# Pairing the x products of two batches in a LoRA-conditioned mixture-of-experts layer

## The chip, the cores and the metric

The kernel runs on one core of a Trainium2 chip. The metric is the time of the program on the device in microseconds; the median of several runs counts. All arithmetic is in float32.

## The reference

For 8 batches of 256 tokens with 1024 channels, x is passed through a low-rank adapter (rank 16, one of 8 adapters, chosen by batch), then through a mixture of 8 experts (top 2, softmax over the two logits), and added to x:

```python
B_sel, A_sel = B[adapter_ids], A[adapter_ids]
Bx = einsum('bnr' <- 'bni,bri')            # x times B of the batch's adapter, rank 16
h  = einsum('bno' <- 'bnr,bor') of Bx, A_sel
gate_logits = h @ gate_w                   # 8 experts
top_vals, top_idx = top_k(gate_logits, 2)
w_e = onehot(top_idx) weighted by softmax(top_vals)
out = x + sum over e of w_e[e] * (h @ expert_w[e])
```

## The kernel before

The kernel never forms h. It multiplies each expert's weights by all eight adapters' A first (M = A times W, rank rows), which does not depend on x, and then applies to each batch a product with only 128 contracted rows (8 experts by 16 ranks).

**Steps.** There are 16 steps, one for each expert and half of the output columns. In a step `experts_product` makes K = 8 products of a 128x128 part of A with a 128x512 part of the expert's weights, summed in one of the four banks of `ps_P`. In the trace each float32 product is two matmul instructions, so a step has 16 rows of L506. VectorE (`even_adapters`) and ScalarE (`odd_adapters`) copy the results from `ps_P` to `M_sb` in lines 141 (whole rows) and 146 (half rows); from step 4 on an even step waits for the copies of two steps before.

**Batches.** Between the steps TensorE does small work for the batches. `BxT_product(b)` multiplies x of batch b by the B of its adapter (staged by POOL in `BG_now`): 8 products of 32 output rows, four side by side in the array (`tile_position`), into `ps_B[b % 2]`. It comes after step b + 3 (`x_after`, FIRST_X = 3). ScalarE copies the result to `BxT` (`copy_BxT`). In the next step, behind the first two expert products, `Bx_transposes(b)` turns it back into the upper half of `ps_B[b % 2]`. VectorE's `route(b)` reduces it to `Bx`, computes the gate's logits, the top 2 and the weights in 17 counted operations (`routed`), with one exponential from ScalarE (`exps`), and writes `G`, the weighted Bx of all experts. One step later `g_transposes(b)` turns G into the lower half of `ps_B[b % 2]`, and ScalarE copies it to `GT` (`copy_GT`).

**Finals.** `final(v)` makes 4 products (8 rows of L566) of GT of batch v % 8 with `M_now`, ScalarE's copy of the M of the batch's adapter (`stage_M`), and VectorE adds the result to x (`add`, line 446). Finals 0 to 4 run after steps 10 to 14, the other eleven after step 15.

**Order.** Each engine's order is written out by hand as a loop over the steps. A step of TensorE is: two expert products, the Bx transposes, the g transposes, six expert products, the x product, the early final. An iteration of ScalarE is: the BxT copy, the `ps_P` copies, the GT copy, the exponential, M_now for the early final, a store. One of VectorE is: the `ps_P` copies, the adds, the route. SP issues the weights of each step in two halves into eight slots (a slot is filled again when its matmuls are done) and x of batch b behind the weights of step b + 3. POOL only stages `BG_now`.

Of the kernel before, what the change touches and what calls it, by code (L numbers as in the profile page):

```python
# [5 lines left out]
P = 128  # L6
# [9 lines left out]
ROUTE_OPS = 17  # L16
GAP_OP = 7
WARM_UP = 5
SLOTS = 8
FIRST_X = 3  # L20
FIRST_FINAL = 10
EARLY = 5
M_BUFFERS = 4
# [4 lines left out]
def adaln_ffn(nc, x_dram, ids, A_dram, B_cols, gate_dram, W_dram, AG_dram, out_dram):  # L28
    _, NB, C, S = x_dram.shape
# [17 lines left out]
    with ExitStack() as ctx:  # L47
        def sb(name, shape, dt=F32):
            return ctx.enter_context(nc.sbuf_tensor(name, shape, dt))
# [28 lines left out]
        M_now = [sb(f"M_now{n}", [P, N]) for n in range(M_BUFFERS)]  # L78

        x_keep = sb("x_keep", [P, NB, C, S])  # L80
        BxT = sb("BxT", [P, S])
        Bx = [sb(f"Bx{q}", [P, J, R]) for q in range(2)]
        top = sb("top", [P, J, LANES8])
        top_no = sb("top_no", [P, J, LANES8], U32)
# [68 lines left out]

        def x_after(step):
            b = step - FIRST_X
            return b if 0 <= b < NB else None

        def final_after(step):
# [84 lines left out]
        @block.scalar  # L243
        def _(act):
            act.dma_start(gate_sb[:], gate_dram).then_inc(gate_landed, DMA)
            act.dma_start(ids_sb[:], ids.rearrange("(a b) -> a b", a=1).to_broadcast([P, NB])).then_inc(ids_landed, DMA)

            def odd_adapters(pair, part):
                if part is whole:
                    act.wait_ge(W_used, 4 * pair + 4)  # L250
                else:
                    act.wait_ge(odd_rows, 2 * pair + 1)
                    act.wait_ge(even_rows, 2 * pair + 1)
                for j in range(PAIRS):
                    last = part(nc.scalar.copy, pair, j, 1)
                last.then_inc(odd_rows, 1)

            def odd_adapters_after(step):
                if step >= 1:
                    odd_adapters((step - 1) // 2, whole if step % 2 else first_half)  # L260

            def copy_BxT(b):
                act.wait_ge(BxT_done, b * QUADS + QUADS)
                nc.scalar.copy(BxT[:], ps_B[b % 2][:, 0:S]).then_inc(BxT_copied, 1)  # L264

            def exps(b):
                act.wait_ge(routed, b * ROUTE_OPS + GAP_OP)
                nc.scalar.activation(exp_gap[:], gap[:], ACT.Exp).then_inc(exp_done, 1)  # L268

            def copy_GT(b):  # L270
                act.wait_ge(GT_done, b + 1)
                nc.scalar.copy(GT[:, b, :], ps_B[b % 2][:, 0:S]).then_inc(GT_copied, 1)

            def stage_M(v):
                b, blk = v % NB, v // NB
                a = act.value_load(ids_sb[0:1, b:b + 1], min_val=0, max_val=NA - 1)  # L276
                if v >= M_BUFFERS:
                    act.wait_ge(F_done, (v - M_BUFFERS + 1) * FB)
                nc.scalar.copy(M_now[v % M_BUFFERS][:], M_sb[:, bass.ds(a + blk * NA, 1), :].rearrange("p b n -> p (b n)")  # L279
                               ).then_inc(M_staged, 1)  # L280

            act.wait_ge(AG_done, QUADS)
            nc.scalar.copy(AG_parts[:], ps_X[1][:, 0:P]).then_inc(AG_copied, 1)
            act.wait_ge(AG_folded, 1)
            nc.scalar.copy(AG_rows[0:E, :], ps_X[0][0:E, 0:P]).then_inc(AG_rows_copied, 1)
            act.wait_ge(AG_rows_copied, 1)
            act.dma_start(AG_dram, AG_rows[0:E, :]).then_inc(AG_stored, DMA)
            act.wait_ge(AG_stored, DMA)
            act.dma_start(AG_all[:].rearrange("p e n -> p (e n)"),
                          AG_dram.rearrange("(o e) n -> o (e n)", o=1).to_broadcast([P, E * P])).then_inc(AG_landed, DMA)  # L290
            act.wait_ge(ids_landed, DMA)
            for step in range(STEPS):
                b = x_after(step - 1)
                if b is not None:
                    copy_BxT(b)
                odd_adapters_after(step - 1)
                turned = x_after(step - 2)
                if turned is not None:
                    copy_GT(turned)
                if b is not None:  # L300
                    exps(b)
                v = final_after(step)
                if v is not None:
                    if v == 0:
                        act.wait_ge(odd_rows, E)
                        act.wait_ge(even_rows, E)
                    stage_M(v)
                    if v >= 1:
                        act.wait_ge(F_added, v * FB)
                        store(act, v - 1, 0)  # L310

            pair = STEPS // 2 - 1
            act.wait_ge(W_used, 4 * pair + 2)
            for j in range(PAIRS):
                last = whole(nc.scalar.copy, pair, j, 1)
            last.then_inc(odd_rows, 1)
            for v in range(EARLY, NB):
                stage_M(v)
            act.wait_ge(F_added, EARLY * FB)
            store(act, EARLY - 1, 0)  # L320
            act.wait_ge(W_used, 4 * pair + 4)
            for j in range(PAIRS // 2, PAIRS):
                last = whole(nc.scalar.copy, pair, j, 0)
            last.then_inc(last_wholes[1], 1)
            act.wait_ge(odd_rows, 2 * pair + 1)
            for j in range(PAIRS // 2, PAIRS):
                first_half(nc.scalar.copy, pair, j, 1)
            act.wait_ge(last_wholes[1], 1)
            for j in range(PAIRS // 2, PAIRS):
                last = first_half(nc.scalar.copy, pair, j, 0)  # L330
            last.then_inc(odd_rows, 1)
            act.wait_ge(odd_rows, STEPS)
            act.wait_ge(even_rows, STEPS)
            for v in range(NB, 2 * NB):
                stage_M(v)
                if EARLY <= v - 4 < NB:
                    act.wait_ge(F_added, (v - 3) * FB)
                    store(act, v - 4, 0)

        @block.vector  # L340
        def _(dve):
# [27 lines left out]
            def route(b):  # L369
                q = b % 2  # L370
# [6 lines left out]
                def steps_done():  # L377
                    dve.wait_ge(routed, b * ROUTE_OPS + n[0])
# [38 lines left out]
                steps_done()  # L417
                step(nc.vector.tensor_tensor(w_e[:], hot[:, :, 0, :], hot[:, :, 1, :], ALU.add))
                steps_done()
                for j in range(J):  # L420
                    last = nc.vector.tensor_tensor(G[q][:, j, :, :],
                                                   Bx[q][:, j, 0:R].unsqueeze(1).to_broadcast([P, E, R]),
                                                   w_e[:, j, :].unsqueeze(2).to_broadcast([P, E, R]), ALU.mult)
# [38 lines left out]
            for step in range(STEPS):  # L462
                even_adapters_after(step - 1)
                v = final_after(step - 1)
                if v is not None:
                    add(v)
                b = x_after(step - 1)
                if b is not None:
                    route(b)

# [17 lines left out]
        def _(pe):  # L488
# [22 lines left out]
            def BxT_product(b):  # L511
                q = b % 2
                pe.wait_ge(BG_staged, b + 1)
                pe.wait_ge(x_landed[b], DMA)
                if b >= 2:
                    pe.wait_ge(GT_copied, b - 1)
                for c in range(C):
                    n = c % QUADS
                    part = nc.tensor.matmul(ps_B[q][n * Q:(n + 1) * Q, 0:S], BG_now[q][:, c, :], x_keep[:, b, c, :],  # L519
                                            start=(c < QUADS), stop=(c >= C - QUADS), tile_position=(0, n * Q))  # L520
                    if c >= C - QUADS:
                        part.then_inc(BxT_done, 1)

            def Bx_transposes(b):
                q = b % 2
                pe.wait_ge(BxT_copied, b + 1)
                for j in range(J):
                    last = nc.tensor.transpose(ps_B[q][:, BX_AT + j * P:BX_AT + (j + 1) * P],  # L528
                                               BxT[:, j * P:(j + 1) * P], ident[:])
                last.then_inc(Bx_done, 1)  # L530

            def g_transposes(b):
# [57 lines left out]
            for step in range(STEPS):  # L590
                if step == 1:
                    pe.wait_ge(A_swapped, 2)
                if step >= BANKS and step % 2 == 0:
                    pe.wait_ge(odd_rows, step - 2)
                    pe.wait_ge(even_rows, step - 2)
                b = x_after(step - 1)
                experts_product(step, 0, 2)
                if b is not None:
                    Bx_transposes(b)
                turned = x_after(step - 2)  # L600
                if turned is not None:
                    g_transposes(turned)
                experts_product(step, 2, K)
# [1 line left out]
                    gate_product()  # L605
                if step == 1:
                    gate_fold()
                b = x_after(step)
                if b is not None:
                    BxT_product(b)  # L610
                v = final_after(step)
                if v is not None:
# [35 lines left out]
```

## Time and profile before

| | |
|---|---|
| median of 3 runs | 165.19 us (165.11, 165.19, 166.47) |
| the profiled execution, in all | 166.24 us |
| its span, first to last instruction | 164.1 us |
| TensorE busy | 157.2 us, 96% of the span |
| VectorE busy | 92.4 us, 56% |
| ScalarE busy | 57.0 us, 35% |
| mean granted TensorE clock | 0.999 of 2.4 GHz |
| moved by DMA | 52.05 MB, mean 317 GB/s |

The profiled execution is one of several, and its span is the time between its first and last instruction; the rest of its time lies around the span. Busy times of TensorE are modelled at their ends, so what a group of matmuls costs is read from the start of its first to the start of the next group. In the trace PE is TensorE's matmuls, PEld its weight loads, DVE is VectorE, ACT ScalarE, SP and POOL the queues of those names.

### The profile page before, as it was taken

What the parts mean: (1) busy time and instruction counts of PE and PEld (TensorE: products, weight loads), DVE (VectorE), ACT (ScalarE), POOL (GpSimd) and SP (SyncE); (2) the same over time, 40 slices, a digit from 0 to 9 for tenths busy, and PEclk for the clock granted to TensorE, in tenths of its full rate; (3) what the DMA queues carried; (4) which work ended last, traced back from release to release, by engine and by line L of the source; (5) the groups of instructions that cost most, each with busy time, mean ns of one, the idle gap of its engine ahead of it and who ended that gap; (6) DMA issues with size and microseconds to landing.
All of it is one profiled execution on the core that took longest, in us unless ns stands there. A gap on an engine that the chain in (4) does not pass through costs nothing.

```text
span 164.1 us, 1817 instructions
## 1 busy us (share of the span) xinstructions
PE 157.2 (96%) x572; PEld 81.9 (50%) x572; DVE 92.4 (56%) x262; ACT 57.0 (35%) x109; POOL 4.2 (3%) x21
## 2 busy tenths in 40 slices
PE   6699999999999999999999999999999999989991
PEld 5244434434353544444443555464646464778880
DVE  0030051516867786777777694795308830699772
ACT  3000001906070615152433434268007572655300
POOL 4000100000000000000000000000000000000000
PEclk9999999999999999999999999999999999999999
DMA  4899999999999999999999999794110303009986
GB/s 106 318 430 413 427 425 416 418 416 427 421 419 421 421 421 415 425 415 429 421 417 417 419 427 393 222 391 194 60 68 0 132 0 128 0 38 403 388 323 256
DMA packets 9816, 52.05 MB, mean 317 GB/s; under 512 B 1352, under 2 KB 1872, under 8 KB 4944
## 3 DMA queue, kind: packets, MB, share of 16 engines
q1 hardware_dynamic: 8208, 47.19, 71.1%
q10 hardware_dynamic: 1600, 4.76, 7.3%
q8 instruction: 4, 0.07, 0.2%
q14 instruction: 4, 0.03, 0.1%
HBM read 43.55 MB, written 8.39 MB: 317 GB/s over the span
## 4 chain that ended last, share of the span: by engine, by line
PE 91%; DVE 3%; DMA 3%; issue 0%; ACT 0%; ACTq 0%; SPq 0%; DVEq 0%
PE ps_P L506 70%; PE ps_X L566 7%; PE ps_B L519 5%; PE ps_P L566 4%; DMA W_sb<-W_dram 3%; PE ps_B L566 2%; DVE M_sb L146 2%; PE ps_B L528 1%; PE ps_B L536 1%; DVE M_sb L141 1%; DVE x_keep L446 0%; ACT M_now L279 0%; PE ps_X L578 0%; ACTq L276 0%; SPq L181 0%
## 5 line engine op out<-in xcount | busy, mean ns | idle before, releaser
L506 PE MATMUL ps_P<-W_sb,A_T 128*128 128x512 f32 x256 | 117.1, 606 | 1.4 <-DMA W_sb<-W_dram 1.4
L506 PEld LDWEIGHTS ps_P<-W_sb,A_T 128*128 128x128 f32 x256 | 47.9, 193 | 56.4 <-issue 55.6
L141 DVE COPY M_sb<-ps_P 32x512 f32<-32x512 f32 x30 | 20.6, 686 | 31.0 <-PE ps_P L506 30.7
L141 ACT COPY M_sb<-ps_P 32x512 f32<-32x512 f32 x34 | 19.6, 577 | 22.9 <-PE ps_P L506 17.4
L146 DVE COPY M_sb<-ps_P 16x512 f32<-16x512 f32 x32 | 22.0, 686 | 5.9 <-ACT M_sb L141 5.3
L146 ACT COPY M_sb<-ps_P 16x512 f32<-16x512 f32 x32 | 18.5, 577 | 2.0 <-DVE x_keep L446 1.6
L566 PE MATMUL ps_X<-GT,M_now 128*128 128x256 f32 x64 | 15.2, 381 | 0.0
L446 DVE TENSOR_TENSOR x_keep<-x_keep,ps_X 128x512 f32<-128x512 f32 x16 | 10.7, 685 | 6.6 <-PE ps_X L566 6.5
L566 PEld LDWEIGHTS ps_X<-GT,M_now 128*128 128x128 f32 x64 | 12.1, 190 | 3.7 <-issue 2.1
L264 ACT COPY BxT<-ps_B 128x256 f32<-128x256 f32 x8 | 3.0, 372 | 29.9 <-PE ps_B L519 29.9
L279 ACT COPY M_now<-M_sb 128x512 f32 x16 | 9.7, 617 | 6.7 <-PE ps_P L566 2.8
L566 PE MATMUL ps_P<-GT,M_now 128*128 128x256 f32 x40 | 9.4, 382 | 0.5 <-ACT M_now L279 0.5
L519 PE MATMUL ps_B<-x_keep,BG_now 128*32 128x256 f32 x128 | 8.6, 385 | 0.0
L566 PEld LDWEIGHTS ps_P<-GT,M_now 128*128 128x128 f32 x40 | 7.5, 190 | 1.8 <-ACT M_now L279 0.9
L519 PEld LDWEIGHTS ps_B<-x_keep,BG_now 128*32 128x32 f32 x128 | 3.3, 109 | 7.4 <-issue 6.1
L387 DVE TENSOR_TENSOR AG_Bx<-AG_all,Bx 128x256 f32<-128x256 f32 x8 | 3.4, 426 | 6.4 <-DVE Bx L384 5.4
L446 DVE TENSOR_TENSOR x_keep<-x_keep,ps_P 128x512 f32<-128x512 f32 x9 | 5.9, 683 | 0.9 <-PE ps_P L566 0.9
L353 DVE COPY A_T<-A_T 128x512 f32<-128x512 f32 x2 | 0.8, 424 | 9.1 <-DMA A_T<-A_dram 9.1
L268 ACT ACTIVATE exp_gap<-gap 128x2 f32<-128x2 f32 x8 | 1.6, 204 | 12.0 <-DVE gap L397 12.0
L566 PE MATMUL ps_B<-GT,M_now 128*128 128x256 f32 x24 | 5.7, 379 | 0.0
L384 DVE TENSOR_REDUCE Bx<-ps_B 128x32 f32<-128x128 f32 x8 | 2.3, 291 | 5.5 <-PE ps_B L528 5.5
L566 PEld LDWEIGHTS ps_B<-GT,M_now 128*128 128x128 f32 x24 | 4.6, 190 | 1.0 <-issue 0.5
(47 smaller groups left out, 55.9 us busy)
## 6 DMA issues: line engine op xcount, KB each, us to landing
W_sb<-W_dram SPq DMA_DIRECT2D x30, 1024.0 KB, 20.1
x_keep<-x_dram SPq DMA_DIRECT2D x8, 1024.0 KB, 25.0
out_dram<-x_keep ACTq DMA_DIRECT2D x8, 512.0 KB, 2.8
out_dram<-x_keep SPq DMA_DIRECT2D x7, 512.0 KB, 2.9
W_sb<-W_dram SPq DMA_DIRECT2D x3, 512.0 KB, 6.7
W_sb<-W_dram SPq DMA_DIRECT2D x2, 256.0 KB, 4.4
BT_sb<-B_cols_dram SPq DMA_DIRECT2D x1, 512.0 KB, 11.9
AG_all<-AG_rows_dram ACTq DMA_DIRECT2D x1, 512.0 KB, 9.0
```

Source lines behind the costliest of these rows:

```text
L141: return copy(M_sb[Q * i:Q * i + Q, blk * NA + 2 * j + odd_adapter, :], ps_P[Q * j:Q * j + Q, n, :])
L146: return copy(M_sb[Q * i:Q * i + R, blk * NA + 2 * j + odd_adapter, :], ps_P[Q * j:Q * j + R, n, :])
L264: nc.scalar.copy(BxT[:], ps_B[b % 2][:, 0:S]).then_inc(BxT_copied, 1)
L279: nc.scalar.copy(M_now[v % M_BUFFERS][:], M_sb[:, bass.ds(a + blk * NA, 1), :].rearrange("p b n -> p (b n)")).then_inc(M_staged, 1)
L384: step(nc.vector.tensor_reduce(Bx[q][:], parts[:, :, 0:R, :], mybir.AxisListType.X, ALU.add))
L387: step(nc.vector.tensor_tensor(AG_Bx[:], AG_all[:, :, bass.ds(a * R, R)].unsqueeze(1) .to_broadcast([P, J, E, R]), Bx[q][:].unsqueeze(2).t ...
L446: nc.vector.tensor_tensor(kept, kept, F_banks(v)[g], ALU.add).then_inc(F_added, 1)
L506: ins = nc.tensor.matmul(ps_P[:, n, :], A_T[step % 2][:, kk, :], W_sb[slot][:, k, :], start=(kk == 0), stop=(kk == K - 1))
L519: part = nc.tensor.matmul(ps_B[q][n * Q:(n + 1) * Q, 0:S], BG_now[q][:, c, :], x_keep[:, b, c, :], start=(c < QUADS), stop=(c >= C - QUADS ...
L528: last = nc.tensor.transpose(ps_B[q][:, BX_AT + j * P:BX_AT + (j + 1) * P], BxT[:, j * P:(j + 1) * P], ident[:])
L536: last = nc.tensor.transpose(ps_B[q][:, j * P:(j + 1) * P], G[q][:, j, :, :].rearrange("p e r -> p (e r)"), ident[:])
L566: last = nc.tensor.matmul(out, M_now[v % M_BUFFERS][:, cc * P:(cc + 1) * P], GT[:, b, :], start=True, stop=True)
```

## The change

The x products of two batches run one behind the other after every second step, steps 4, 6, 8 and 10 (`pair_after`), instead of one batch after each of steps 3 to 10. `BxT` becomes two buffers. ScalarE copies both results, and TensorE makes the Bx transposes of both batches in the following step. The routing stays at one batch a step, in iteration b + 5 instead of b + 4 (`routed_in`), and the g transposes and GT copies move with it, to step b + 6. So batch 7 is routed in iteration 12 and its g transposes are in step 13. Three waits are new or changed: an x product waits for the GT copy of the first batch of the pair before, and for the first operation of the route of two batches before; VectorE waits for the g transposes of two batches before, before it writes G.

```diff
--- before.py
+++ after.py
@@ -18,6 +18,7 @@
 WARM_UP = 5
 SLOTS = 8
 FIRST_X = 3
+FIRST_PAIR = 4
 FIRST_FINAL = 10
 EARLY = 5
 M_BUFFERS = 4
@@ -78,7 +79,7 @@
         M_now = [sb(f"M_now{n}", [P, N]) for n in range(M_BUFFERS)]
 
         x_keep = sb("x_keep", [P, NB, C, S])
-        BxT = sb("BxT", [P, S])
+        BxT = [sb(f"BxT{q}", [P, S]) for q in range(2)]
         Bx = [sb(f"Bx{q}", [P, J, R]) for q in range(2)]
         top = sb("top", [P, J, LANES8])
         top_no = sb("top_no", [P, J, LANES8], U32)
@@ -155,6 +156,14 @@
             b = step - FIRST_X
             return b if 0 <= b < NB else None
 
+        def pair_after(step):
+            b = step - FIRST_PAIR
+            return (b, b + 1) if 0 <= b < NB and b % 2 == 0 else ()
+
+        def routed_in(step):
+            b = step - FIRST_PAIR - 1
+            return b if 0 <= b < NB else None
+
         def final_after(step):
             v = step - FIRST_FINAL
             return v if 0 <= v < EARLY else None
@@ -261,7 +270,7 @@
 
             def copy_BxT(b):
                 act.wait_ge(BxT_done, b * QUADS + QUADS)
-                nc.scalar.copy(BxT[:], ps_B[b % 2][:, 0:S]).then_inc(BxT_copied, 1)
+                nc.scalar.copy(BxT[b % 2][:], ps_B[b % 2][:, 0:S]).then_inc(BxT_copied, 1)
 
             def exps(b):
                 act.wait_ge(routed, b * ROUTE_OPS + GAP_OP)
@@ -290,13 +299,13 @@
                           AG_dram.rearrange("(o e) n -> o (e n)", o=1).to_broadcast([P, E * P])).then_inc(AG_landed, DMA)
             act.wait_ge(ids_landed, DMA)
             for step in range(STEPS):
-                b = x_after(step - 1)
-                if b is not None:
+                for b in pair_after(step - 1):
                     copy_BxT(b)
                 odd_adapters_after(step - 1)
-                turned = x_after(step - 2)
+                turned = routed_in(step - 1)
                 if turned is not None:
                     copy_GT(turned)
+                b = routed_in(step)
                 if b is not None:
                     exps(b)
                 v = final_after(step)
@@ -417,6 +426,8 @@
                 steps_done()
                 step(nc.vector.tensor_tensor(w_e[:], hot[:, :, 0, :], hot[:, :, 1, :], ALU.add))
                 steps_done()
+                if b >= 2:
+                    dve.wait_ge(GT_done, b - 1)
                 for j in range(J):
                     last = nc.vector.tensor_tensor(G[q][:, j, :, :],
                                                    Bx[q][:, j, 0:R].unsqueeze(1).to_broadcast([P, E, R]),
@@ -464,7 +475,7 @@
                 v = final_after(step - 1)
                 if v is not None:
                     add(v)
-                b = x_after(step - 1)
+                b = routed_in(step)
                 if b is not None:
                     route(b)
 
@@ -513,7 +524,8 @@
                 pe.wait_ge(BG_staged, b + 1)
                 pe.wait_ge(x_landed[b], DMA)
                 if b >= 2:
-                    pe.wait_ge(GT_copied, b - 1)
+                    pe.wait_ge(GT_copied, b - b % 2 - 1)
+                    pe.wait_ge(routed, (b - 2) * ROUTE_OPS + 1)
                 for c in range(C):
                     n = c % QUADS
                     part = nc.tensor.matmul(ps_B[q][n * Q:(n + 1) * Q, 0:S], BG_now[q][:, c, :], x_keep[:, b, c, :],
@@ -526,7 +538,7 @@
                 pe.wait_ge(BxT_copied, b + 1)
                 for j in range(J):
                     last = nc.tensor.transpose(ps_B[q][:, BX_AT + j * P:BX_AT + (j + 1) * P],
-                                               BxT[:, j * P:(j + 1) * P], ident[:])
+                                               BxT[q][:, j * P:(j + 1) * P], ident[:])
                 last.then_inc(Bx_done, 1)
 
             def g_transposes(b):
@@ -593,11 +605,10 @@
                 if step >= BANKS and step % 2 == 0:
                     pe.wait_ge(odd_rows, step - 2)
                     pe.wait_ge(even_rows, step - 2)
-                b = x_after(step - 1)
                 experts_product(step, 0, 2)
-                if b is not None:
+                for b in pair_after(step - 1):
                     Bx_transposes(b)
-                turned = x_after(step - 2)
+                turned = routed_in(step - 1)
                 if turned is not None:
                     g_transposes(turned)
                 experts_product(step, 2, K)
@@ -605,8 +616,7 @@
                     gate_product()
                 if step == 1:
                     gate_fold()
-                b = x_after(step)
-                if b is not None:
+                for b in pair_after(step):
                     BxT_product(b)
                 v = final_after(step)
                 if v is not None:
```

## Rows read from the trace of the kernel before

**Rows 1.** The page, parts 1 and 2: TensorE's busy time, granted clock, DMA share.

```profile
PE 157.2 (96%) x572; PEld 81.9 (50%) x572; DVE 92.4 (56%) x262; ACT 57.0 (35%) x109; POOL 4.2 (3%) x21
...
PEclk9999999999999999999999999999999999999999
DMA  4899999999999999999999999794110303009986
```

**Rows 2.** The page, part 4: the chain that ended last, by engine.

```profile
PE 91%; DVE 3%; DMA 3%; issue 0%; ACT 0%; ACTq 0%; SPq 0%; DVEq 0%
```

**Rows 3.** Timeline of PE, a steady step: start us, us to last end, what, count.

```profile
61.92 1.07 PE L519 MATMUL ps_B<-x_keep,BG_now 128*32 128x256 f32 x16
62.92 1.98 PE L506 MATMUL ps_P<-W_sb,A_T 128*128 128x512 f32 x4
64.75 0.38 PE L528 MATMUL ps_B<-ident,BxT 128*128 128x128 f32 x2
...
65.18 5.32 PE L506 MATMUL ps_P<-W_sb,A_T 128*128 128x512 f32 x12
70.43 1.07 PE L519 MATMUL ps_B<-x_keep,BG_now 128*32 128x256 f32 x16
```

**Rows 4.** Timeline of PE, late steps with finals 1 and 2.

```profile
106.08 1.89 PE L566 MATMUL ps_X<-GT,M_now 128*128 128x256 f32 x8
...
109.52 0.38 PE L536 MATMUL ps_B<-ident,G 128*128 128x128 f32 x2
109.74 5.32 PE L506 MATMUL ps_P<-W_sb,A_T 128*128 128x512 f32 x12
114.89 1.89 PE L566 MATMUL ps_X<-GT,M_now 128*128 128x256 f32 x8
```

**Rows 5.** Timelines of PE and PEld in small windows around one x product.

```profile
44.39 0.59 PE L506 MATMUL ps_P<-W_sb,A_T 128*128 128x512 f32 x1
44.92 0.42 PE L519 MATMUL ps_B<-x_keep,BG_now 128*32 128x256 f32 x4
...
45.16 0.61 PE L519 MATMUL ps_B<-x_keep,BG_now 128*32 128x256 f32 x8
...
45.59 0.40 PE L519 MATMUL ps_B<-x_keep,BG_now 128*32 128x256 f32 x4
45.92 0.70 PE L506 MATMUL ps_P<-W_sb,A_T 128*128 128x512 f32 x1
...
44.91 0.16 PEld L519 LDWEIGHTS ps_B<-x_keep,BG_now 128*32 128x32 f32 x8 [0.76 <-issue]
...
45.91 0.30 PEld L506 LDWEIGHTS ps_P<-W_sb,A_T 128*128 128x128 f32 x2 [0.41 <-issue]
```

**Rows 6.** Timeline of ACT: the copy of BxT behind that product.

```profile
46.13 0.37 ACT L264 COPY BxT<-ps_B 128x256 f32<-128x256 f32 x1 [3.27 <-PE ps_B L519]
```

**Rows 7.** Timeline of DVE: the last route, then the copies and adds of step 12.

```profile
100.91 0.29 DVE L384 TENSOR_REDUCE Bx<-ps_B 128x32 f32<-128x128 f32 x1 [1.25 <-PE ps_B L528]
...
104.96 0.49 DVE L421 TENSOR_TENSOR G<-Bx,w_e 128x128 f32<-128x128 f32 x2
106.28 2.78 DVE L141 COPY M_sb<-ps_P 32x512 f32<-32x512 f32 x4 [0.83 <-PE ps_P L506]
109.09 1.28 DVE L446 TENSOR_TENSOR x_keep<-x_keep,ps_X 128x512 f32<-128x512 f32 x2
```

**Rows 8.** Timeline of PE: the first x product and step 4's first matmuls.

```profile
36.63 1.07 PE L519 MATMUL ps_B<-x_keep,BG_now 128*32 128x256 f32 x16
37.63 1.98 PE L506 MATMUL ps_P<-W_sb,A_T 128*128 128x512 f32 x4
```

**Rows 9.** Line 172, window 14 to 16 us: one weight load, step 4's second half.

```profile
L172 SPq DMA_DIRECT2D W_sb<-W_dram x1: 327/327/327, 14.8 to 14.8; - x1
...
DMA to landing us min/median/max: 23.1/23.1/23.1
```

**Rows 10.** Timeline of ACT: M_now staged behind the exponential of batch 7.

```profile
103.98 0.62 ACT L279 COPY M_now<-M_sb 128x512 f32 x1 [0.43 <-issue]
```

## The prediction

> **What bounds the kernel now.** I read the page from the top. TensorE is busy for 157.2 of 164.1 us, its granted clock is 0.9 or more of 2.4 GHz (the upper of its two levels) in every slice, and the DMA engines are full for the first half and more [rows 1]. So either TensorE or the arrival of the weights could set the pace. The chain of waits decides: 91% of it is TensorE [rows 2]. A microsecond taken out of TensorE's stream before the last expert product is then a microsecond off the end, as long as nothing feeding TensorE falls behind. I therefore price TensorE's order first, and then look for who could be late.
>
> The timeline of TensorE gives the price of a step. In the steady stretch, from one x product to the next, a step takes 70.43 - 61.92 = 8.51 us [rows 3]. In a late step twelve expert matmuls take 114.89 - 109.74 = 5.15 us, 0.43 each, and two transposes take 0.22 us, 0.11 each [rows 4]. (A program product is two matmul instructions, so K = 8 products are 16 rows of 0.43.) A steady step has 16 expert matmuls, 6.87 us, and four transposes, 0.43 us. What is left, 8.51 - 6.87 - 0.43 = 1.21 us, is the price of one batch's x product. It is more than the 1.00 us between its first matmul and the next expert matmul [rows 3].
>
> **Where the 1.21 us go.** Small windows around one x product show it [rows 5]. Its 16 matmuls run four abreast, in four quads. The quads start 0.215 us apart (45.16 to 45.59 is two of them), so four of them stream for 0.86 us. The rest lies at the ends, 0.34 us in sum (1.20 in all, the last hundredth is rounding):
> - entry: from the last expert matmul (44.39) to the first quad is 0.53 us instead of 0.43, 0.10 more; the x weights start to load only at 44.91, with the array at rest
> - first quad: 0.24 us instead of 0.215, 0.025 more, its own weight load
> - exit: the last quad begins at 45.59 and the next expert weights load only at 45.91, that is 0.33 us to the next matmul instead of 0.215, 0.115 more
> - the first expert matmul behind it has its weight load uncovered: four expert matmuls take 64.75 - 62.92 = 1.83 us [rows 3] instead of 1.72, 0.10 more.
>
> **The change, part by part.** *The x products.* The same 128 matmuls run, but in four groups of 32 (after steps 4, 6, 8 and 10) instead of eight of 16. Inside a quad chain the weights of the next quad are loaded while one streams: eight weight loads sit in the first 0.16 us, for two quads [rows 5]. If the seam between the two batches is like the seam between two quads of one, a pair costs 8 x 0.215 + 0.34 = 2.06 us instead of 2.40. Four pairs save 4 x 0.34 = 1.36 us. The bounds of the seam: nothing (1.36 us saved), or all of an exit and an entry (0.34 us, nothing saved). I take nothing, because the second batch's matmuls have the same shape, and the waits between them are on things long done (below). A seam that costs only what quads with semaphore increments might cost, the 0.115 us of the last quad (I cannot tell a drain from the four increments by these rows), would leave 0.225 x 4 = 0.90 us.
>
> The Trainium skill, "TensorEngine Tiling (Array Packing)", section Key Properties, says that changing the tiling mode, not just the tile, drains TensorE. The 0.10 and 0.115 us at the ends agree with it, and by it the seam of a pair is free. The Trainium skill, "TensorE: Matmul & The Clock Gate", section "Wait — 56ns, not 53.3ns?", speaks against this change: it says that with hardware decode off the sequencer spends about 62 ns on a matmul. An estimate by that page, for a burst with nothing queued: 32 matmuls take 1.98 us rather than 1.72, which leaves 0.07 us of the 0.34. The row shows 54 ns a matmul in a burst of 16, behind a queue that had time to fill; a burst of 32 is not in this trace.
>
> *The transposes.* Their number stays at 32, at 0.11 us each. In the rows a run of two costs half a run of four, with no fixed part [rows 3, 4], so moving them costs nothing.
>
> *The copies of BxT.* ScalarE copied 0.54 us after the start of the last quad (45.59 to 46.13) and took 0.37 us [rows 5, 6]. In a pair the first copy runs under the second product, the second ends 0.91 us after the last quad's start; the transposes come at 0.33 + 1.82 = 2.15. Margin 1.2 us, as before: cost 0. The second BxT buffer lets both be done before either is read.
>
> *Routing.* Still one batch a step, one step later than before. VectorE's queue in a step is four copies of 2.78 us together and a route of 4.5 us (100.91 to 105.45) [rows 7]: 7.3 us against a mean step of 8.51 - 0.17 = 8.33. In odd steps the route waits for the Bx transposes of its pair, which are now six in a row: the reduction starts as before, 0.4 us behind the first one. It ends 5.0 us after it; the g transposes of that batch are a step later, some 7.5 us after it. For the odd batches everything is there early: their route can start behind the whole-row copies of the even step (3 us into it), ends near 7.6, and is read 1.9 us into the next step, which begins at 7.1 + 2.06 = 9.2. Cost 0, margin over 2 us in both.
>
> *The added waits.* The second product's wait for the route of two batches before asks for its first operation, 3 us into a step that reaches the product at 7. The GT_copied wait asks for a copy made about 3 us into the same step. VectorE's wait for GT_done before writing G asks for transposes a step earlier. All are met: cost 0. If one were not, TensorE would stand with all the expert matmuls behind it.
>
> *The weights.* Step 3 has no x product now, so step 4 starts 1.1 us earlier: at 36.53 instead of 37.63 (its predecessor's product was entered at 36.63) [rows 8]. The narrowest load is the second half of step 4's weights, issued at 14.8 and landed 23.1 us later, at 37.9 [rows 9]. It is needed at 36.53 + 8 x 0.43 = 39.97; margin 2.1 us (it was 3.5). The issue is bound to matmuls of step 0, which don't move. Cost 0. The order of SP's queue is the same, and POOL's staging of BG_now, released by the first product of a pair, has more than a step.
>
> *The early finals.* Final 2, after step 12, needs M_now from ScalarE, which now stands behind the exponential of batch 7, which waits for VectorE's route(7), which stands behind four copies and the adds of final 1. From the start F of final 1: copies from 0.20, adds end at 110.37, F + 4.29 [rows 7]; the route starts at F + 4.33. In step 11 now, M_now's copy ended 104.60 - 100.91 = 3.69 us behind the route's first reduction, with the exponential between them [rows 7, 10]. So M_now is ready at F + 8.02. Final 2 starts at F + 8.81 (114.89 - 106.08) [rows 4]. Margin 0.8 us: cost 0, but this is the thinnest place. Batch 6 in step 11 has 1.7 us by the same rows.
>
> *The sum.* -1.36 us, all else 0. The profiled span becomes 162.7 us. That execution took 166.24 us in all, above the median of 165.19, though runs of 165.11 and 166.47 stand beside it; I take the difference off the median: 165.19 - 1.36 = 163.83 us, 0.8% less.
>
> **Rivals.**
> 1. *The seam costs part or all of an exit and entry*, by the four increments, or because the short matmuls outrun what is queued. For it: no burst of 32 is in the trace, and the last quad is longer than the others for a reason that two stories explain. Against: quads 2 to 4 follow one another at 0.215 us. By the two bounds: 164.3 to 165.2 us.
> 2. *Slower: M_now for final 2 is late.* Place: ScalarE's queue in step 12, behind the exponential. TensorE stands from F + 8.8 on. It costs what the delay exceeds 0.8 us; it eats the gain at a delay of 0.8 + 1.36 = 2.2 us and ends 1% slower (1.65 us) at 3.8 us. For it: every link but one is new in this order. Against: all durations repeat within 0.02 us in the trace. At a delay of 3 us the time is 166.0 us.
> 3. *More is saved than the ends*, because a wait that the trace counts to no one shrinks too, or the changed run falls on the lower side of the spread. Only 0.29 us more makes it over 1%: 163.3 us. No row of the trace speaks for it.
>
> **How the numbers follow.** About 1%, 1.65 us, is what a measurement of this kernel can tell from no change. Forecast (163.5 to 164.2): 0.55. Rival 1: 0.22. Rival 2: 0.06, of which half is slower by over 1%. Rival 3: 0.17. The range 163.1 to 165.2 takes in rivals 1 and 3. Faster by over 1% is rival 3 and a little of the forecast, 0.20; slower over 1% is 0.04; the rest, 0.76, is within 1%.
>
> **What would show it.** In the timeline after: four groups of 32 x matmuls, each 1.86 to 1.87 us from first matmul to next expert matmul; 2.0 or more tells of rival 1, and small windows at the seam show where. Two steps together take 16.67 us instead of 17.01. In the list of waits TensorE waits for nothing but its first weights and the one M_now of the tail, as before; a new wait for M_now before final 2 is rival 2. The sum is wrong if the expert matmuls' spacing changes, or if TensorE shows a wait for weights in step 4.

## The result and the profile after

| | before | after |
|---|---|---|
| median | 166.12 us (20 runs, 165.11 to 167.15) | 164.87 us (20 runs, 163.88 to 165.59) |
| profiled execution, in all | 166.24 us | 164.12 us |
| its span | 164.1 us | 162.1 us |
| from step 2's first matmul to the last final | 135.97 us | 134.63 us |

The ratio is 0.9935, with a 95% interval from 0.9917 to 0.9952: 0.65% faster (1.08 us; the two medians differ by 1.25 us), and clear of no change. The predicted difference of 1.36 us was 0.8% (a ratio of 0.9918), at the edge of the interval. The kernel before, timed in more runs, has a median 0.93 us above the one that the prediction started from.

Two stretches of the program make up this result, and they behave differently. The timeline of TensorE after shows both (start in us, time to the last end, what, count; L517 are the expert matmuls, L531 the x products, L540 and L548 the Bx and g transposes, L578 the finals, L590 and L598 the gate's products, L584 the warm-up):

```profile
1.53 2.50 PE L584 MATMUL ps_X<-ident 128*128 128x128 f32 x10 [1.53 <-POOL ident L229]
5.20 8.97 PE L517 MATMUL ps_P<-W_sb,A_T 128*128 128x512 f32 x16 [1.17 <-DMA W_sb<-W_dram]
14.10 0.65 PE L590 MATMUL ps_X<-A_T,gate_wide 128*32 128x128 f32 x16
14.68 7.13 PE L517 MATMUL ps_P<-W_sb,A_T 128*128 128x512 f32 x16
21.74 0.39 PE L598 MATMUL ps_X<-AG_parts,fold 128*8 128x128 f32 x2
22.05 20.87 PE L517 MATMUL ps_P<-W_sb,A_T 128*128 128x512 f32 x48
42.85 1.93 PE L531 MATMUL ps_B<-x_keep,BG_now 128*32 128x256 f32 x32
44.72 1.98 PE L517 MATMUL ps_P<-W_sb,A_T 128*128 128x512 f32 x4
46.54 0.60 PE L540 MATMUL ps_B<-ident,BxT 128*128 128x128 f32 x4
...
59.31 1.93 PE L531 MATMUL ps_B<-x_keep,BG_now 128*32 128x256 f32 x32
61.17 1.98 PE L517 MATMUL ps_P<-W_sb,A_T 128*128 128x512 f32 x4
62.99 0.60 PE L540 MATMUL ps_B<-ident,BxT 128*128 128x128 f32 x4
63.43 0.38 PE L548 MATMUL ps_B<-ident,G 128*128 128x128 f32 x2
63.65 7.03 PE L517 MATMUL ps_P<-W_sb,A_T 128*128 128x512 f32 x16
70.52 0.38 PE L548 MATMUL ps_B<-ident,G 128*128 128x128 f32 x2
70.73 5.32 PE L517 MATMUL ps_P<-W_sb,A_T 128*128 128x512 f32 x12
75.98 1.93 PE L531 MATMUL ps_B<-x_keep,BG_now 128*32 128x256 f32 x32
...
156.68 1.89 PE L578 MATMUL ps_P<-GT,M_now 128*128 128x256 f32 x8
```

From pair to pair two steps take 75.98 - 59.31 = 16.67 us, twice the 8.51 of [rows 3] less 0.35. A pair of x products, which answers to the 1.00 us of a single one in [rows 3], takes 61.17 - 59.31 = 1.86 us. The same two anchors in the timeline of the kernel before:

```profile
22.70 14.00 PE L506 MATMUL ps_P<-W_sb,A_T 128*128 128x512 f32 x32
...
158.67 1.89 PE L566 MATMUL ps_P<-GT,M_now 128*128 128x256 f32 x8
```

From 22.70 to 158.67 are 135.97 us, from 22.05 to 156.68 after are 134.63 us: 1.34 us less. The two profiled spans differ by 2.0 us. The other 0.65 us of that (22.70 against 22.05) lie before step 2, where the change touches nothing.

The seam between the two batches, in small windows of the first pair (quads start at 43.31, 43.52, 43.74, 43.95, 44.17 and 44.39; "x8" are two quads that overlap):

```profile
43.31 0.61 PE L531 MATMUL ps_B<-x_keep,BG_now 128*32 128x256 f32 x8
43.52 0.61 PE L531 MATMUL ps_B<-x_keep,BG_now 128*32 128x256 f32 x8
43.74 0.61 PE L531 MATMUL ps_B<-x_keep,BG_now 128*32 128x256 f32 x8
...
44.39 0.40 PE L531 MATMUL ps_B<-x_keep,BG_now 128*32 128x256 f32 x4
44.72 0.70 PE L517 MATMUL ps_P<-W_sb,A_T 128*128 128x512 f32 x1
```

The fourth quad, the last of batch 0, starts at 43.52 and the fifth, of batch 1, at 43.74: 0.22 us, as inside a batch. Only the eighth has the long tail, 0.33 us, of [rows 5]. The seam is free.

TensorE's waits after, from the list of waits (who, for what, us in total, times, longest), are the ones of before; none of the new waits shows:

```profile
PE ps_X L584 <- POOL ident L229: 1.5, 1, 1.5
PE ps_P L517 <- DMA W_sb<-W_dram: 1.2, 1, 1.2
PE ps_P L578 <- ACT M_now L288: 0.5, 1, 0.5
```

### The profile page after: what moved, and what is told of

It is laid out like the page before. It is cut to its first block, busy times and chain, and to the rows that moved or that the text cites. A ratio compares the mean times of both kernels' runs of the same rounds, so it can differ in the third digit from the quotient of the medians.

```text
span 162.1 us, 1829 instructions
## 1 busy us (share of the span) xinstructions
PE 155.4 (96%) x572; PEld 82.5 (51%) x572; DVE 92.2 (57%) x262; ACT 57.1 (35%) x109; POOL 4.2 (3%) x21
## 4 chain that ended last, share of the span: by engine, by line
PE 91%; DVE 3%; DMA 2%; issue 0%; ACT 0%; ACTq 0%; SPq 0%; DVEq 0%
PE ps_P L517 70%; PE ps_X L578 8%; PE ps_B L531 5%; PE ps_P L578 4%; DMA W_sb<-W_dram 2%; PE ps_B L578 2%; DVE M_sb L147 2%; PE ps_B L540 1%; PE ps_B L548 1%; DVE M_sb L142 1%; DVE x_keep L457 0%; ACT M_now L288 0%; PE ps_X L590 0%; ACTq L285 0%; SPq L190 0%
## 5 line engine op out<-in xcount | busy, mean ns | idle before, releaser
L517 PE MATMUL ps_P<-W_sb,A_T 128*128 128x512 f32 x256 | 115.6, 603 | 1.2 <-DMA W_sb<-W_dram 1.2
L517 PEld LDWEIGHTS ps_P<-W_sb,A_T 128*128 128x128 f32 x256 | 48.1, 193 | 56.2 <-issue 54.9
L578 PE MATMUL ps_X<-GT,M_now 128*128 128x256 f32 x64 | 15.2, 381 | 0.0
L578 PEld LDWEIGHTS ps_X<-GT,M_now 128*128 128x128 f32 x64 | 12.1, 190 | 3.7 <-issue 2.3
L578 PE MATMUL ps_P<-GT,M_now 128*128 128x256 f32 x40 | 9.4, 382 | 0.5 <-ACT M_now L288 0.5
L578 PEld LDWEIGHTS ps_P<-GT,M_now 128*128 128x128 f32 x40 | 7.5, 190 | 1.8 <-ACT M_now L288 0.9
L531 PE MATMUL ps_B<-x_keep,BG_now 128*32 128x256 f32 x128 | 7.7, 382 | 0.0
L531 PEld LDWEIGHTS ps_B<-x_keep,BG_now 128*32 128x32 f32 x128 | 3.8, 109 | 5.1 <-issue 3.0
L578 PE MATMUL ps_B<-GT,M_now 128*128 128x256 f32 x24 | 5.7, 379 | 0.0
L578 PEld LDWEIGHTS ps_B<-GT,M_now 128*128 128x128 f32 x24 | 4.6, 190 | 1.0 <-issue 0.5
```

Of the source, the lines that this page charges most:

```text
L517: ins = nc.tensor.matmul(ps_P[:, n, :], A_T[step % 2][:, kk, :], W_sb[slot][:, k, :], start=(kk == 0), stop=(kk == K - 1))
L578: last = nc.tensor.matmul(out, M_now[v % M_BUFFERS][:, cc * P:(cc + 1) * P], GT[:, b, :], start=True, stop=True)
```

## The experiments

Each run left a profile. Since the start of the program varies from run to run, I read each kernel by its stretch from step 2's first expert matmul to the first matmul of the last final, beside the median ratio.

| kernel | visits to the x products | stretch | against before | ratio (95%) |
|---|---|---|---|---|
| before | 8 | 135.97 us | | 1 |
| the change | 4 | 134.63 us | -1.34 | 0.9935 (0.9917 to 0.9952) |
| the change, second timing | 4 | 134.64 us | -1.33 | 0.9927 (0.9896 to 0.9958) |
| the change, third timing | 4 | 134.63 us | -1.34 | 0.9933 (0.9905 to 0.9962) |
| all but the pairing | 8 | 135.98 us | +0.01 | 1.0007 (0.9981 to 1.0032) |
| four batches side by side | 2 | 133.96 us | -2.01 | 0.9870 (0.9837 to 0.9902) |
| the same, second timing | 2 | 133.96 us | -2.01 | 0.9908 (0.9879 to 0.9936) |
| each product in two halves | 16 | 138.66 us | +2.69 | 1.0157 (1.0115 to 1.0198) |
| one increment a product | 4 | 134.63 us | -1.34 | one run |
| late route of batch 7 | 4 | 136.24 us | +0.27 | one run |

**The change again.** 

> The changed kernel again, beside the three that follow, on the same chip. Theory A (a visit of TensorE to the 32-column products costs 0.34 us at its ends, and four visits are gone): 1.36 us, 0.8%, under the kernel before, in the median and from step 2's first matmul to the end. Theory C (part of the first comparison was the spread of the start): the same stretch differs by 1.36 us while whole runs differ by 0.8 to 1.9 us.

The stretch is 134.64 us and the ratio 0.9927. The expectation held: the medians of this timing differ by 1.38 us, the stretch repeats within 0.01 us, and single executions of the same kernel lay between 164.12 and 165.34 us.

**All of the change but the pairing.** A program with the routing a step later, two BxT buffers and the waits, but single products:

```diff
         def pair_after(step):
-            b = step - FIRST_PAIR
-            return (b, b + 1) if 0 <= b < NB and b % 2 == 0 else ()
+            b = step - FIRST_PAIR + 1
+            return (b,) if 0 <= b < NB else ()
...
-                if b >= 2:
-                    pe.wait_ge(GT_copied, b - b % 2 - 1)
+                if b >= 3:
+                    pe.wait_ge(GT_copied, b - 2)
+                if b >= 2:
                     pe.wait_ge(routed, (b - 2) * ROUTE_OPS + 1)
```

> All of the change but the pairing: two BxT buffers, routing, g transposes and GT copies a step later, the added waits; the x products are made one batch at a time after steps 3 to 10 as before. Theory A: eight visits again, so the time of the kernel before, 0 plus or minus 0.2 us, and 8.50 us a steady step. Rival B (the later routing and the second buffer brought the gain, not the pairing): 1.1 to 1.4 us under the kernel before.

The stretch is 135.98 us, that of before, and the ratio 1.0007. A steady step, from one x product to the next in its timeline:

```profile
62.46 1.07 PE L532 MATMUL ps_B<-x_keep,BG_now 128*32 128x256 f32 x16
63.46 1.98 PE L517 MATMUL ps_P<-W_sb,A_T 128*128 128x512 f32 x4
...
70.96 1.07 PE L532 MATMUL ps_B<-x_keep,BG_now 128*32 128x256 f32 x16
```

8.50 us, as in [rows 3]. The second buffer, the later routing and the added waits neither give nor cost anything. Rival B is out: the gain is the pairing.

**Four batches side by side.** The products of batches 0 to 3 come after step 6, of 4 to 7 after step 10. They share the two banks of `ps_B` two by two, and the Bx transposes are made one batch a step, just ahead of its route:

```diff
-BG_now = [sb(f"BG_now{q}", [P, C, Q]) for q in range(2)]
-BxT = [sb(f"BxT{q}", [P, S]) for q in range(2)]
+BG_now = [sb(f"BG_now{q}", [P, C, Q]) for q in range(FOUR)]
+BxT = [sb(f"BxT{q}", [P, S]) for q in range(FOUR)]
...
+        def four_after(step):
+            b = step - FIRST_FOUR
+            return tuple(range(b, b + FOUR)) if 0 <= b < NB and b % FOUR == 0 else ()
+        def x_out(b):
+            return ps_B[b // 2 % 2], b % 2 * S
...
-                for b in pair_after(step - 1):
-                    Bx_transposes(b)
+                b = routed_in(step)
+                if b is not None:
+                    Bx_transposes(b)
```

> The x products of four batches side by side, after steps 6 and 10: two visits instead of four. The Bx transposes are made one batch a step; BG_now and BxT have four buffers; final v waits for its own GT. Theory A: 0.68 us less than the changed kernel, 2.04 us (1.2%) under the kernel before, if the weights of steps 5 and 6, which are now wanted up to 2.6 us earlier, have landed. A group of 64 matmuls takes 16 x 0.215 + 0.14 = 3.58 us to the next expert matmul. If the burst outruns what is queued (rival 1 of the prediction), the group takes 3.7 to 4.2 us. If the weights are late, a wait for W_sb appears in steps 5 or 6 and the gain is that much smaller.

```profile
22.72 34.60 PE L523 MATMUL ps_P<-W_sb,A_T 128*128 128x512 f32 x80
57.25 3.66 PE L537 MATMUL ps_B<-x_keep,BG_now 128*32 128x256 f32 x64
60.84 1.98 PE L523 MATMUL ps_P<-W_sb,A_T 128*128 128x512 f32 x4
...
156.68 1.89 PE L589 MATMUL ps_P<-GT,M_now 128*128 128x256 f32 x8
```

The group takes 60.84 - 57.25 = 3.59 us, and the stretch is 133.96 us: 2.01 us under before and 0.67 under the change, as theory A has it. The five steps with 80 expert matmuls in a row take 34.53 us from first matmul to the x products, 0.43 a matmul, so no weights were late. The burst of 64 ran at 56 ns a matmul from its start to the next expert matmul, 54 inside a chain of quads. The Trainium skill, "TensorE: Matmul & The Clock Gate", section "Wait — 56ns, not 53.3ns?", gives about 62 ns of sequencer time a matmul with hardware decode off; an estimate by it for 64 matmuls is 3.97 us. The trace has 3.59, so that bound does not act here; which of the two ways of decoding was in use no run tells.

This version is the fastest of all. I timed it again because its interval touched that of the change:

> The version with four batches side by side again, because the intervals of it and of the changed kernel touch. Theory A: 1.1 to 1.3% under the kernel before, 0.4% under the changed kernel; 133.96 us from step 2's first matmul to the start of the last final. If its lower median was a matter of the start, both kernels come out alike.

> The changed kernel a third time, beside the version with four batches side by side: 0.7 to 0.9% under the kernel before; 134.63 us from step 2's first matmul to the start of the last final.

The two came out at 0.9908 and 0.9933, medians of 164.64 and 165.11 us on the same chip. The stretch was 133.96 us again, but both times miss what I expected: 0.92% instead of 1.1 to 1.3, and 0.67% instead of 0.7 to 0.9. The part on the spread below says where the rest is. The intervals overlap in both comparisons; what sets the two kernels apart is the stretch, which is 0.67 us shorter in each trace of it.

**Each product in two halves.** The kernel before, with the first four products of a batch ahead of the last expert product of the step and the other four behind it:

```diff
-                experts_product(step, 2, K)
+                b = x_after(step)
+                experts_product(step, 2, K - 1)
+                if b is not None:
+                    BxT_product(b, 0, QUADS)
+                experts_product(step, K - 1, K)
...
-                    BxT_product(b)
+                    BxT_product(b, QUADS, C)
```

> The kernel before with each x product cut in two: its first four products stand before the last expert product of the step, its last four behind it. The same matmuls, sixteen visits instead of eight. Theory A: 8 x 0.34 = 2.7 us slower than before (1.6%), 8.84 us a steady step. If 0.115 us of the 0.34 belong to the four semaphore increments, whose number does not change: 8 x 0.225 = 1.8 us slower. Rival B: 0.

2.69 us longer, for eight more visits: 0.336 us each. With two, four, eight and sixteen visits the stretch is 133.96, 134.63, 135.97 and 138.66 us: a straight line of 0.335 us a visit. This run also settles what the longer last quad is, since the first half of a product increments no semaphore:

```profile
36.26 0.64 PE L520 MATMUL ps_B<-x_keep,BG_now 128*32 128x256 f32 x8
36.82 1.12 PE L506 MATMUL ps_P<-W_sb,A_T 128*128 128x512 f32 x2
37.88 0.64 PE L520 MATMUL ps_B<-x_keep,BG_now 128*32 128x256 f32 x8
38.45 1.98 PE L506 MATMUL ps_P<-W_sb,A_T 128*128 128x512 f32 x4
```

The half without increments takes 0.56 us to the next expert matmul, the half with four increments 0.57.

**One increment a product.**

```diff
-                    if c >= C - QUADS:
-                        part.then_inc(BxT_done, 1)
+                part.then_inc(BxT_done, 1)
```

(The new line stands behind the loop, so only the last matmul counts up; the waits on `BxT_done` ask for a quarter of the old numbers.)

> The changed kernel with one semaphore increment for each x product (on its last matmul) instead of four. Asks what the 0.115 us at the end of the last quad are. If they are the array running empty before the full-width weights may load: 1.86 us from a pair's first matmul to the next expert matmul, as in the changed kernel, and the same stretch from step 2 to the end. If they are the four increments: 1.75 to 1.78 us, and about 0.4 us less in all.

```profile
59.36 1.93 PE L531 MATMUL ps_B<-x_keep,BG_now 128*32 128x256 f32 x32
61.22 1.98 PE L517 MATMUL ps_P<-W_sb,A_T 128*128 128x512 f32 x4
```

1.86 us and the same stretch. Three increments fewer a product save TensorE nothing, and the half without any increment has the same tail. So the 0.115 us are not the increments; they belong to leaving the narrow products.

**The route of batch 7 made late.** Four reductions of 512 elements ahead of it:

```diff
                 b = routed_in(step)
+                if b == NB - 1:
+                    dve.wait_ge(x_landed[b], DMA)
+                    for n in range(LATE):
+                        nc.vector.tensor_reduce(spare[:, n:n + 1], x_keep[:, b, 0:2, :], mybir.AxisListType.XY, ALU.add)
                 if b is not None:
                     route(b)
```

> The changed kernel with four extra reductions of 512 elements on VectorE ahead of the route of batch 7 (their results are not used), about 0.7 us each by the 0.42 us of 256 elements and the 0.69 us of the 512-element copies: 2.8 us in all. Tests the thinnest place of the prediction. If M_now for final 2 follows the route through the exponential and has 0.9 us to spare, TensorE waits for M_now before final 2 for 1.9 us and the stretch from step 2 to the end is 1.9 us longer. If something else gives way (the g transposes of batch 7, the adds), more. If ScalarE's copy does not depend on the route, 0.

The timelines of VectorE, ScalarE and TensorE:

```profile
108.00 2.46 DVE L484 TENSOR_REDUCE spare<-x_keep 128x1 f32<-128x512 f32 x4
110.37 0.28 DVE L395 TENSOR_REDUCE Bx<-ps_B 128x32 f32<-128x128 f32 x1
...
112.80 0.20 ACT L279 ACTIVATE exp_gap<-gap 128x2 f32<-128x2 f32 x1 [4.79 <-DVE gap L408]
113.43 0.62 ACT L290 COPY M_now<-M_sb 128x512 f32 x1 [0.42 <-issue]
...
103.78 1.89 PE L584 MATMUL ps_X<-GT,M_now 128*128 128x256 f32 x8
...
114.10 1.99 PE L584 MATMUL ps_X<-GT,M_now 128*128 128x256 f32 x8 [1.34 <-ACT M_now L290]
```

From the start F of final 1 (103.78) the route starts at F + 6.59, against F + 4.22 in the change, 2.37 us later (the four reductions took 2.46 us, not the 2.8 I took them for). Final 2 starts at F + 10.32 against F + 8.82, 1.50 later. So 0.87 us of the delay were absorbed and the rest stood on TensorE. The stretch is 1.61 us longer; some 0.1 of it is final 2's own first matmuls, 1.99 us to their last end instead of 1.89, with their weight load uncovered. The chain from route through exponential to M_now exists, and its slack is what the profile of the change shows below, 0.93 us, within 0.06.

## Why the prediction was right where it was, and where it was wrong

**The price of the ends: right.** The sum had 1.36 us for four visits of 0.34. The stretch of the trace after is 1.34 us shorter, and the line through four kernels has 0.335 a visit. The mechanism and its size are those of the sum.

**The seam: right, and it carried the sum.** It was taken at nothing; the small windows show 0.22 us from quad to quad across it. Rival 1 fell in both its forms: the increments cost nothing, and a burst of 64 is as dense as one of 16.

**The transposes, copies, added waits, weights: right, all at nothing.** The kernel with the later routing, the second buffer and the added waits but without the pairing has the stretch of before. It says nothing of the weights, since its x products still begin after step 3. For these the timeline after speaks: the 48 expert matmuls of steps 2 to 4 take 42.85 - 22.05 = 20.80 us, 0.43 each, with no wait in step 4. The four transposes in a row take 46.97 - 46.54 = 0.43 us, 0.11 each.

**The thinnest place: right in size.** In the change, VectorE's copies, adds and route of step 12 and ScalarE's M_now:

```profile
104.07 2.79 DVE L142 COPY M_sb<-ps_P 32x512 f32<-32x512 f32 x4 [1.04 <-PE ps_P L517]
106.89 1.29 DVE L457 TENSOR_TENSOR x_keep<-x_keep,ps_X 128x512 f32<-128x512 f32 x2
108.09 0.28 DVE L393 TENSOR_REDUCE Bx<-ps_B 128x32 f32<-128x128 f32 x1
...
110.52 0.20 ACT L277 ACTIVATE exp_gap<-gap 128x2 f32<-128x2 f32 x1 [2.41 <-DVE gap L406]
111.14 0.62 ACT L288 COPY M_now<-M_sb 128x512 f32 x1 [0.42 <-issue]
...
112.69 1.89 PE L578 MATMUL ps_X<-GT,M_now 128*128 128x256 f32 x8
```

M_now is ready at 111.76 and final 2 starts at 112.69: 0.93 us to spare where the prediction had 0.8 (it took the route to start 0.1 us later behind final 1 than it did). It did not become rival 2, and the late-route run shows what rival 2 would have cost.

**Wrong: what a measurement can tell.** This is the step that failed. The prediction said that about 1%, 1.65 us, is what a measurement of this kernel can tell from no change, and so put 0.76 on "within 1%", although its own sum was a gain of 0.8%. No row stood behind that 1%. With 20 runs of each kernel the interval is 0.17%, 0.29 us, to either side, and the measured 0.65% is clear of no change by more than three times that. A sum of 0.8%, on which the forecast itself had 0.55, ought to have been forecast as a gain.

**Wrong as well: the base.** The absolute time, 163.8 us, hung on a median of three runs, 165.19, that was 0.93 us below the median of twenty. The measured 164.87 lies in the range by luck: it is outside the forecast's 163.5 to 164.2 and inside the 164.3 to 165.2 of rival 1, whose mechanism the runs refute. By the later median the same sum gives 166.12 - 1.36 = 164.76 us, beside the 164.87 measured.

**Where the spread sits.** In the ten traces read here the stretch of one kernel repeats within 0.01 us. Step 2's first matmul, before which TensorE's and SP's order is the same in all of them, starts anywhere between 21.95 us (the second timing of the change) and 23.45 us (all but the pairing), and at 22.05 and 23.35 in two traces of the same kernel. The start of that second one, the change's third timing:

```profile
5.56 9.90 PE L517 MATMUL ps_P<-W_sb,A_T 128*128 128x512 f32 x16 [1.53 <-DMA W_sb<-W_dram]
15.39 0.65 PE L590 MATMUL ps_X<-A_T,gate_wide 128*32 128x128 f32 x16
15.97 7.13 PE L517 MATMUL ps_P<-W_sb,A_T 128*128 128x512 f32 x16
23.03 0.39 PE L598 MATMUL ps_X<-AG_parts,fold 128*8 128x128 f32 x2
```

Against the timeline at the head of the result, step 0 starts 0.36 us later, when its first weights have landed, and takes 9.83 us to the gate's products instead of 8.90; step 1 takes the same 7.06. So most of this difference arises inside step 0, whose 16 matmuls take 6.87 us later in the program. The expert matmuls of the same trace by line, once from 5 to 10 us and once from 12 to 15 us (ns, least, median and most; first and last start):

```profile
L517 PE MATMUL ps_P<-W_sb,A_T x6: 1057/1057/1190, 5.6 to 10.0; 128*128 128x512 f32 x6
...
L517 PE MATMUL ps_P<-W_sb,A_T x9: 592/592/593, 11.4 to 14.9; 128*128 128x512 f32 x9
```

The same matmul at first takes 1.06 us instead of 0.59. In small windows the early ones start 0.85 us apart (6.54, 7.40, 8.25, 9.11, 9.96), twice the 0.43 of all later ones. In the first trace of the change the pace doubles at about 9 us, in this one at about 11 us, and in all ten somewhere between 8 and 11.5 us; each us that it comes later costs half a us. That is the pace of the lower of the two clock levels. The profile's granted clock does not show it: it reads full speed in these slices, here and in the 9s of [rows 1], so the level is read from the spacing alone. TensorE had run its ten warm-up matmuls and stood still until step 0; what decides when the pace doubles, the runs don't show. In the trace before, step 0 takes 14.75 - 5.42 = 9.33 us, some 2.4 more than at full pace. The prediction's working had no line for step 0; both these 2.4 us and the 1.5 us by which the starts of step 2 differ are larger than the whole change.

Not all of the spread is there. The time outside the span was 2.0 us in the first trace of the change and 2.6 in the third timing.

**Why the times show less than the stretch.** In every trace 5.4 us lie between the start of the last final and the end of the span. If that and the stretch are the same in executions without a trace, a run's span gives the start of its step 2, as an estimate. By the spans on record the kernel before started step 2 at a median of 22.8 us and the change at 23.0 in the third timing, which is 0.2 of the 0.26 us by which the difference of these two medians falls short of 1.34. For four batches side by side the estimate is 22.4 us in the first timing and 23.1 in the second, which is nearly all of the 0.77 us between its two medians. In the first comparison, 1.08 us by the ratio (interval 0.80 to 1.38), the spans of the kernel before are not on record, so there the cause stays open.

## What to carry to other kernels

A short group of narrow products inside a stream of full-width ones pays at its ends, whatever its length; count the visits, not the matmuls, and put such groups together until a buffer, a landing or a due time stops it. Before calling a small difference unmeasurable, see where the spread arises, and take the bar from the interval of runs, not from a round number. Here a stretch of the trace that leaves out the noisy start told 0.01 us, where twenty runs told 0.3.

## What the runs showed of the hardware

- A visit of the 32-column products between full-width ones costs 0.335 us at a granted clock of 2.4 GHz: 0.10 on entry, 0.025 at the first quad, 0.115 on leaving, 0.10 at the first full-width matmul, whose weight load is uncovered. The Trainium skill, "TensorEngine Tiling (Array Packing)", section Key Properties, says that a change of tiling mode drains TensorE; the ends agree, and it gives no price. That the array runs empty is the reading of the gaps; the price and that it is one per visit are what the runs show.
- The gate's fold, two matmuls with 8 weight columns and no tile position, pays about the same: in the timeline after, 14.68 to 21.74 is 7.06 us for 16 expert matmuls of 6.87 behind another narrow group (0.10 and 0.09 over), and 21.74 to 22.05 is 0.31 for two of 0.11 (0.09 over). The full-width transposes and finals pay nothing (four transposes take 0.43 us, the eight matmuls of a final 1.73). So the price seems to go with narrow weights rather than with four products abreast; one group of this kind, and no run made for it, is all that speaks for it.
- Four increments on the last quad and one on its last matmul give the same 1.86 us, so the count of increments is not on TensorE's path here.
- The first expert matmuls of a run start 0.85 us apart and the later ones 0.43, in every trace, while the profile's granted clock reads 1.00 for both. The change of pace comes between 8 and 11.5 us, and step 0 takes 8.6 to 10.0 us where the matmuls of a later step take 6.87.
